# Neighbour lists of 40 in place of 32 for the max-pooling of a four-layer graph network

**Profiler page.** How to read it: one execution, slowest core, us unless ns; L and a number is a source line. 1 busy time by engine, 2 the same in 40 slices (tenths; PEclk the granted TensorE clock), 3 DMA queues, 4 the chain that set the end, 5 groups by cost and what they waited for, 6 DMA issues and landing times.

```text
span 1999.1 us, 32178 instructions
## 1 busy us (share of the span) xinstructions
PE 1316.2 (66%) x8485; PEld 861.0 (43%) x8485; DVE 1460.5 (73%) x3624; ACT 681.2 (34%) x1335; POOL 845.9 (42%) x909
## 2 busy tenths in 40 slices
PE   4899972045556555553586766349998776777677
PEld 3566651034445444442464444245555771111111
DVE  5899992278888888876578788582226425999998
ACT  3666610000000000001467777230001105766776
POOL 0000004267767777730146665300001007777755
PEclk9899995555555555555799899659997797888899
DMA  4899921032221112232213222300000213222211
GB/s 129 288 318 331 322 48 46 8 86 50 49 47 48 50 50 50 50 35 81 65 33 69 47 58 40 108 1 1 1 1 0 93 4 18 40 44 53 45 46 41
DMA packets 127400, 144.54 MB, mean 72 GB/s; under 512 B 25106, under 2 KB 110387, under 8 KB 126905
## 3 DMA queue, kind: packets, MB, share of 16 engines
q1 hardware_dynamic: 101472, 93.08, 15.8%
q0 software_dynamic: 25824, 50.18, 12.0%
HBM read 125.52 MB, written 17.66 MB: 72 GB/s over the span
## 4 chain that ended last, share of the span: by engine, by line
PE 32%; DVE 23%; issue 19%; DMA 8%; POOL 8%; DVEq 8%; ACT 1%; SPq 1%; ACTq 0%; POOLq 0%
PE ps L977 9%; PE ps L572 9%; PE ps L1032 4%; POOL arena L653 3%; DVE arena L1764 3%; PE ps L1128 3%; DVEq L1427 3%; PE ps L992 3%; DVE arena L1810 3%; DMA arena<-unit_rows,arena 2%; DVE arena L1770 2%; DVE ps L1419 2%; POOL sorted_lists L610 2%; POOL small L717 1%; POOL attended_rows L685 1%
## 5 line engine op out<-in xcount | busy, mean ns | idle before, releaser
L1032 PE MATMUL ps<-ident_bf,arena 128*128 128x128 bf16 x2272 | 268.0, 312 | 251.1 <-DVE small L1419 217.0
L1032 PEld LDWEIGHTS ps<-ident_bf,arena 128*128 128x128 bf16 x2272 | 230.8, 146 | 288.5 <-DVE small L1419 253.9
L632 POOL DMA_INDIRECT arena<-v_table,index_now x320 | 306.5, 958 | 103.9 <-issue 64.9
L1153 PE MATMUL ps<-arena 128*65 128x512 f32 x384 | 210.4, 676 | 47.4 <-DVE arena L1770 47.2
L708 POOL DMA_INDIRECT arena<-head_rows,arena x144 | 178.0, 1236 | 131.0 <-DVE arena L1759 80.5
L977 PE MATMUL ps<-arena,adj 128*128 128x385 bf16 x1024 | 211.3, 329 | 9.8 <-DVEq L1210 9.8
L653 POOL DMA_INDIRECT arena<-unit_rows,arena x144 | 138.8, 964 | 127.0 <-DVE arena L1573 49.8
L1251 DVE MAX8 arena<-ps 128x8 f32<-128x512 f32 x256 | 176.5, 690 | 8.9 <-PE ps L992 6.1
L1419 DVE CUSTOM_DVE_ANT_0 ps<-arena,ps,small 128x2048 f32<-128x2048 f32 x71 | 167.2, 2354 | 17.1 <-issue 13.2
L572 PE MATMUL ps<-arena,adj 128*128 128x384 bf16 x1024 | 170.0, 328 | 6.8 <-DVEq L1673 6.8
L1419 DVE CUSTOM_DVE_ANT_0 ps<-arena,ps 128x2048 f32<-128x2048 f32 x71 | 163.0, 2296 | 14.9 <-PE ps L1032 8.4
(11 more groups left out here) (267 smaller groups left out, 2239.9 us busy)
## 6 DMA issues: line engine op xcount, KB each, us to landing
arena<-adj_t SPq DMA_DIRECT2D x128, 512.0 KB, 5.3
arena<-v_table,index_now POOLq DMA_INDIRECT x320, 2.6
x_rows<-arena SPq DMA_DIRECT2D x2, 2048.0 KB, 11.4
arena<-unit_rows,arena POOLq DMA_INDIRECT x144
arena<-head_rows,arena POOLq DMA_INDIRECT x144
head_rows<-arena SPq DMA_DIRECT2D x1, 2112.0 KB, 6.7
unit_rows<-arena SPq DMA_DIRECT2D x1, 2096.0 KB, 7.1
v_table<-arena POOLq DMA_DIRECT2D x32, 64.0 KB, 4.6
```

The lines of the kernel that those rows point to most:

```text
L632: pool.indirect_dma_start(gathered[:, s % SLOTS, :], None, table, bass.IndirectOffsetOnAxis(index_now[:, s:s + 1].bitcast(U32), 0)).then_i ...
L1032: ins = nc.tensor.matmul(ps[:, 4 * half + t // 4, (t % 4) * P:(t % 4 + 1) * P], column[:, tt:tt + 1].to_broadcast([P, P]), ident_bf[:], st ...
L1153: ins = nc.tensor.matmul(ps[0:FH + 1, 4 + b * 2 + h, :], cp[:, t, h, :], work3[w][:, h, :], start=(t == 0), stop=(t == T - 1))
```

**Starting point.**

| | before |
|---|---|
| median of 3 runs | 2001.67 us (1999.88 to 2001.74) |
| the profiled execution, its own time | 2000.77 us |
| span of the profile | 1999.1 us |
| mean granted clock of TensorE | 0.764 |
| VectorE busy | 1460.5 us (73%) |
| TensorE busy | 1316.2 us (66%) |
| GpSimd busy | 845.9 us (42%) |
| gathers for the pooling (L632) | x320, 306.5 us busy, 103.9 us idle before |
| halves of dense rows (L1419) | x71 and x71, 167.2 and 163.0 us busy |
| maxima of 512 keys (L1251) | x256, 176.5 us busy, 8.9 us idle before |
| gathers for layers 1 and 3 (L653, L708) | x144 each |

**Reference program.**

```python
x = jax.random.normal(..., (4096, 128), jnp.float32)
w = (1.0 + jnp.arange(4096)) ** (-0.5);  w = w / w.mean()
pij = jnp.clip(0.00195312 * w[:, None] * w[None, :], 0.0, 1.0)
adj = (uniform(4096, 4096) < pij) | eye(4096)        # low node numbers have many neighbours

# layer 0
h = maximum(layernorm(x), 0)
out = maximum(adj @ (h @ weight) + bias, 0)
pooled[n] = max over m with adj[n, m] != 0 of out[m]  # 128 features each
x = x + pooled
# layer 1: softmax of masked cosines, P @ x;  layer 2: normalised adj @ x, times W, relu
# layer 3: two heads of graph attention, softmax of elu scores under a mask
```

**Modification.**

`KEEP` goes from 32 to 40: the lists are found in five rounds of eight (ten steps of `keep` to a tile, spread over the 8 column chunks), every table is as much wider, and a node may have up to 20 turns. The table that gives the tile of a turn has 640 entries in place of 512 and is made by two matmuls and two VectorE instructions. To fit in SBUF, areas move: four of the eight landing places of the gathers lie in the tile `late`, some small tiles in the arena or in `misc`, and the late loops of layers 1 and 3 (which run only beyond 72 turns) load their indices with a DMA.

```diff
-KEEP = 32
+KEEP = 40
 CLASSES = KEEP // 2 + 2
 ROW = KEEP // 2 + 1
+PAIRS = T * KEEP // 2
...
-        keys = view(25728, 4096, F32).rearrange("p (i k) -> p i k", k=KEEP)
+        keys = view(25728, T * KEEP * 4, F32).rearrange("p (i k) -> p i k", k=KEEP)
-        tmp = [view(b, 4096, I32) for b in (0, 4096)]
+        tmp = [view(b, T * KEEP * 4, I32) for b in (0, 5120)]
...
-        flat = view(65792, 4112, I32)
-        gathered = view(69904, SLOTS * 512, F32).rearrange("p (s f) -> p s f", f=F)
+        flat = view(65792, T * KEEP * 4 + 16, I32)
...
-        flat3 = view(67072, FAR * KEEP * 4, I32)
+        flat3 = view(67072, TURNS * 8, I32)
...
+        gathered = [view(70928 + s * 512, 512, F32) for s in range(SLOTS // 2)] + \
+                   [late[:, s * F:(s + 1) * F] for s in range(SLOTS // 2)]
...
-            sp.dma_start(flat3, flat_dram).then_inc(sem("flat_out"), 16)
+            sp.dma_start(flat3, flat_dram[:, 0:TURNS * 2]).then_inc(sem("flat_out"), 16)
...
-            nc.gpsimd.iota(turn_of, [[1, N // SLOTS]], base=0, channel_multiplier=0,
+            nc.gpsimd.iota(turn_of, [[1, PAIRS]], base=0, channel_multiplier=0,
...
-            nc.tensor.matmul(ps[:, 3, :], ones_bf[0:T, :].to_broadcast([T, P]), passed[0:T, :], start=True, stop=True).then_inc(sem("totals"), 1)
+            nc.tensor.matmul(ps[:, 3, :], ones_bf[0:T, :].to_broadcast([T, P]), passed[0:T, 0:NB], start=True, stop=True)
+            nc.tensor.matmul(ps[:, 4, 0:PAIRS - NB], ones_bf[0:T, :].to_broadcast([T, P]), passed[0:T, NB:PAIRS],
+                             start=True, stop=True).then_inc(sem("totals"), 1)
...
                     if not first:
-                        keep(i - 1, 1 - u, k)
+                        for at in range(k * 2 * (KEEP // 8) // CHUNKS, (k + 1) * 2 * (KEEP // 8) // CHUNKS):
+                            keep(i - 1, 1 - u, at)
...
-            c.up(nc.vector.tensor_scalar(turn_tile, ps[0:1, 3, :], float(T - 1), None, ALU.min))
+            c.up(nc.vector.tensor_scalar(turn_tile[:, 0:NB], ps[0:1, 3, :], float(T - 1), None, ALU.min))
+            c.up(nc.vector.tensor_scalar(turn_tile[:, NB:PAIRS], ps[0:1, 4, 0:PAIRS - NB], float(T - 1), None, ALU.min))
...
-                    nc.vector.tensor_tensor(tile(pooled, i), tile(pooled, i), gathered[:, s % SLOTS, :], ALU.max
+                    nc.vector.tensor_tensor(tile(pooled, i), tile(pooled, i), gathered[s % SLOTS], ALU.max
```

More of the change, by code:

```diff
@@ L135, in build @@
         adj_u8 = adj8[:].bitcast(U8)
-        arena = sb("arena", [P, 74000 // 4], F32)
+        arena = sb("arena", [P, 73936 // 4], F32)
         def view(at, nbytes, dt):
@@ L154, in build @@
         slots = view(65792, 512, F32).rearrange("p (b k) -> p b k", b=2)
-        keys = view(25728, 4096, F32).rearrange("p (i k) -> p i k", k=KEEP)
-        tmp = [view(b, 4096, I32) for b in (0, 4096)]
[L158 to L176, removed]
+        keys = view(25728, T * KEEP * 4, F32).rearrange("p (i k) -> p i k", k=KEEP)
+        tmp = [view(b, T * KEEP * 4, I32) for b in (0, 5120)]
+        tri = view(10240, 512, F32)
+        flag = view(10752, 128, F32)
+        cnt = view(10880, 128, F32)
+        seen = view(11008, 128, F32)
+        pos = view(11136, 128, I32)
+        posf = view(11264, 128, F32)
+        ids = view(11392, 128, I32)
+        turns = view(11520, 128, I32)
+        order = view(11648, 128, F32)
+        ends = view(11776, 128, F32)
+        top = view(11904, 128, F32)
+        word_id = view(12032, 128, F32)
+        last = view(12160, 4, F32)
+        last2 = view(12164, 4, F32)
+        busy = view(12168, 4 * (J - BLOCKS), F32)
+        block_no = view(12200, 4 * (J - BLOCKS), F32)
+        lists_out = view(12288, T * ROW * 4, I32).rearrange("p (i w) -> p i w", w=ROW)
+        turn_of = view(14976, PAIRS * 4, F32)
+        passed = view(17536, PAIRS * 2, BF16)
         CELLS = CLASSES * T
         spot = [CLASSES * g0 for g0, _, _ in GROUPS] + [CELLS]
-        member = view(16384, CELLS * 4, F32)
-        place = view(18688, CELLS * 4, F32)
+        member = view(18816, CELLS * 4, F32)
+        place = view(21632, CELLS * 4, F32)
         LIST_END = 16
@@ L185, in build @@
         pooled = view(16384, 16384, F32).rearrange("p (i f) -> p i f", f=F)
-        index = view(65792, 4096, I32)
-        flat = view(65792, 4112, I32)
-        gathered = view(69904, SLOTS * 512, F32).rearrange("p (s f) -> p s f", f=F)
-        sorted_rows = view(69904, T * ROW * 4, I32).rearrange("p (i w) -> p i w", w=ROW)
+        index = view(65792, T * KEEP * 4, I32)
+        flat = view(65792, T * KEEP * 4 + 16, I32)
+        sorted_rows = view(70928, T * ROW * 4, I32).rearrange("p (i w) -> p i w", w=ROW)
         vring = view(24704, 1024, F32).rearrange("p (b f) -> p b f", b=2)
@@ L210, in build @@
         x1_far = view(53632, FAR * 512, F32).rearrange("p (i f) -> p i f", f=F)
-        work = view(65792, 8192, F32).rearrange("p (b c) -> p b c", c=NB)
+        work = view(65728, 8192, F32).rearrange("p (b c) -> p b c", c=NB)
         w0s = view(66432, 512, F32)
@@ L226, in build @@
         x_block = view(65024, 2048, F32).rearrange("p (s f) -> p s f", f=F)
-        flat3 = view(67072, FAR * KEEP * 4, I32)
+        flat3 = view(67072, TURNS * 8, I32)
         RING = 5
         work3 = [view(b, 4096, F32).rearrange("p (h n) -> p h n", h=HEADS)
-                 for b in (0, 4096, 8192, 12288, 69632)]
+                 for b in (0, 4096, 8192, 12288, 69568)]
         sum3 = view(16384, (FAR + 1) * (F + 2) * 4, F32).rearrange("p (i c) -> p i c", c=F + 2)
@@ L257, in build @@
         zero_col = misc[:, 8:9]
-        row_top = misc[:, 31:35]
+        row_top = small[:, 256:260]
         trange = misc[:, 9:17]
@@ L263, in build @@
         s_col = misc[:, 25:27]
-        tneigh = view(73728, T * HEADS * 4, F32).rearrange("p (t h) -> p t h", h=HEADS)
-        control = sb("control", [P, 4, T], I32)
+        tneigh = view(73664, T * HEADS * 4, F32).rearrange("p (t h) -> p t h", h=HEADS)
+        control = sb("control", [P, 3, T], I32)
         row_ids = control[:, 2, :]
-        turn_tile = sb("turn_tile", [P, N // SLOTS], I32)[0:1, :]
-        index_now = sb("index_now", [P, BODY], I32)[:]
+        turn_tile = sb("turn_tile", [P, PAIRS], I32)[0:1, :]
+        index_now = view(49280, BODY * 4, I32)
+        index_late1 = view(65216, 8, I32)
+        index_late3 = view(67648, 8, I32)
         rows_flip = small[0:T, 0:P].bitcast(I32)
@@ L275, in build @@
         ones_col = misc[:, 30:31]
-        best = view(66304, 128, F32)
-        key_col = misc[:, 28:29]
+        best = view(30848, KEEP * 4, F32)
+        key_col = misc[:, 31:32]
         minus_one = misc[:, 29:30]
@@ L280, in build @@
         ones_bf = view(49216, 64, BF16)[:, 0:1]
-        grid = sb("grid", [P, GRID], F32)
+        grid = misc[:, 32:32 + GRID]
         part_self = parts[:, 0:HEADS * T].rearrange("p (h i) -> p h i", h=HEADS)
@@ L579, in _ @@
             nc.gpsimd.memset(ident[:], 0.0).then_inc(sem("id0"), 1)
-            nc.gpsimd.iota(grid[:], [[1, GRID]], base=0, channel_multiplier=0,
+            nc.gpsimd.iota(grid, [[1, GRID]], base=0, channel_multiplier=0,
                            allow_small_or_imprecise_dtypes=True).then_inc(sem("id0"), 1)
@@ L631, in gathers @@
                         wait_reg(pool, sem("used"), r * BODY + s + 1)
-                        pool.indirect_dma_start(gathered[:, s % SLOTS, :], None, table,
+                        pool.indirect_dma_start(gathered[s % SLOTS], None, table,
                                                 bass.IndirectOffsetOnAxis(index_now[:, s:s + 1].bitcast(U32), 0)
@@ L678, in _ @@
                     wait_reg(pool, sem("gain1"), s * 2)
-                    pool.dma_start(index_now[:, 0:2], flat_dram[:, bass.ds(s * 2, 2)]).then_inc(sem("far_index"), 16)
+                    pool.dma_start(index_late1[:, 0:2], flat_dram[:, bass.ds(s * 2, 2)]).then_inc(sem("far_index"), 16)
                     wait_reg(pool, sem("far_index"), s * 16 - (TURNS1 - 1) * 16)
                     for k in range(2):
-                        fetch(landed1[:, k, :], table1, index_now[:, k:k + 1], "late1")
+                        fetch(landed1[:, k, :], table1, index_late1[:, k:k + 1], "late1")
             for i in range(FAR):
@@ L728, in _ @@
                     wait_reg(pool, sem("gained"), s * 2 + 1)
-                    nc.gpsimd.tensor_copy(index_now[:, 0:2], flat3[:, bass.ds(s * 2, 2)]).then_inc(sem("late_index"), 1)
-                    wait_reg(pool, sem("late_index"), s - (TURNS - 1))
+                    pool.dma_start(index_late3[:, 0:2], flat_dram[:, bass.ds(s * 2, 2)]).then_inc(sem("late_index"), 16)
+                    wait_reg(pool, sem("late_index"), s * 16 - (TURNS - 1) * 16)
                     for k in range(2):
-                        land(s, k, index_now[:, k:k + 1], "late")
+                        land(s, k, index_late3[:, k:k + 1], "late")
             pool.wait_ge(sem("sum3"), 2)
```

(2 more changed lines are left out.)

**Predicted.** VectorE was to limit the list finding at 7.45 us a tile, GpSimd the gather rounds. Terms 13 + 3 + 20.8 - 12.6 gave plus 24 us: 2025 us, range 2003 to 2032.

**Effect.** The kernel now needs 0.54% more time.

The changed kernel takes 2012.58 us (median of 6 runs, 2009.23 to 2015.97) where the kernel before takes 2001.49 us beside it (6 runs): 11 us slower, ratio 1.0054 with a 95% interval of 1.0039 to 1.0069. The forecast was 2025 us: the direction was right, and the rise of 24 us more than twice the measured one.

The account below looks back on a forecast made before the run.

Parts of the forecast that it names:

- the list finding: While the lists are found: VectorE becomes the limit at 7.45 us a tile, plus 0.4 us on 32 tiles, 13 us.
- the two added steps: List finding: a fifth round adds two list steps, partly hidden under the maxima, estimated at 0.6 us a tile.
- a step that waits: List finding before the change: a list step alone, waiting for the one before it, takes 0.39 us.
- the 21st round: Gather rounds: four more turns need one more round, bound by GpSimd at 5.19 us for four gathers: plus 20.8 us.
- the start value: Gather rounds: turns summed over the tiles before the change, between 153 and 160, estimated from the degrees as 159.
- the growth of four: Gather rounds: the head tile's lists grow from 16 to 20 turns, four more in the sum.
- fewer dense rows inside the rounds: Gather rounds: bound by GpSimd whatever VectorE has beside them, so fewer dense rows there save nothing.
- those behind them: Five dense rows behind the last round disappear; the pooled rows' load still waits for stores: minus 12.6 us, not 27.
- the tables: Preparing tables of 1280 columns in place of 1024 adds about 3 us.

**Why the prediction was wrong in size and right in direction.**

**The main cause.** The fifth round makes a tile of 128 nodes cost 8.00 us in place of 7.06 us while the lists are found, and this pushes the end of that stage back by 31.0 us. TensorE, which set the pace before, now waits for VectorE. Found and thrown away, with 71 dense rows as before, the fifth round cost 27.6 us (2031.75 against 2004.16 us for the same kernel with four rounds found). What the longer lists save behind it, above all 16 of the 71 dense rows, gave back 19.2 us, and the wider tables and moved areas took about 3 us: 11 us slower.

**Sized too low: the list finding, 13 us forecast, 31 us measured.** The prediction took VectorE as full (right: 0.2 us to spare on a tile) and gave the two added steps 0.6 us together, because part of their latency would hide under the maxima of 512 keys. This is the step that failed: where they stand, nothing hides. (6.82 + 0.6 is 7.42 us, and not the 7.45 that it went on with.) A tile without the loop's edge needs 7.79 us where VectorE alone needed 6.82 us: 0.97 us. (The loop's edge is the place where a loop of two tiles turns round.) The spacing in the timeline says what they are made of. Before the change there was one step to each chunk, with a maximum of 512 keys between it and the next step, so that it had long been finished when the next step needed it. These lines are of the kernel before, chunk 3 of a tile: the step and behind it the bias of the aggregation and the next maximum.

```profile
219.85 0.21 DVE L1244 MATCH_REPLACE8 arena<-arena 128x64 f32<-128x64 f32 x1
219.98 0.28 DVE L1225 TENSOR_TENSOR arena<-arena 128x128 f32<-128x128 f32 x1
220.18 0.69 DVE L1251 MAX8 arena<-ps 128x8 f32<-128x512 f32 x1
```

The next instruction starts 0.13 us after the step, while the step's 0.21 us are still running. In the changed kernel two chunks hold two steps each, the second of which needs the first (timeline, chunk 3, then chunk 7 and the edge to the next tile):

```profile
303.63 0.21 DVE L1250 MATCH_REPLACE8 arena<-arena 128x64 f32<-128x64 f32 x1
303.99 0.23 DVE L1248 MAX8 arena<-arena 128x8 f32<-128x64 f32 x1
304.13 0.27 DVE L1231 TENSOR_TENSOR arena<-arena 128x128 f32<-128x128 f32 x1
...
299.59 0.21 DVE L1248 MAX8 arena<-arena 128x8 f32<-128x64 f32 x1
299.96 0.18 DVE L1242 COPY arena<-arena 128x40 f32 x1 [0.17 <-DVE arena L1248]
300.19 0.70 DVE L1257 MAX8 arena<-ps 128x8 f32<-128x512 f32 x1
```

Here the dependent step starts 0.36 and 0.37 us after its forerunner, not 0.13, and the next maximum 0.23 us behind the copy, where it had been 0.07 us (286.79 to 286.86 in the trace before). Chunk 3 grew by 0.37 us, chunk 7 by 0.54 us (0.37 + 0.23 where 0.07 was, with the maximum in front at 0.61 and 0.60 us), the others by 0.06 us: 0.97 us in all. Read from the spacing alone, 0.23 + 0.24 + 0.16 = 0.63 us are waits and some 0.3 us the steps themselves. With the same ten steps set so that none stands right behind the one that it needs, a tile took 7.24 us, which makes it 0.55 us of waits and 0.42 us of steps. The stage then ended 21 us earlier than in the changed kernel, and the kernel took 1994.56 us, 0.4% faster than before the change (ratio 0.9959, 0.9945 to 0.9973). The forecast had the number for a step that waits (0.39 us) in hand, but it hadn't checked in which chunks `range(k * 10 // 8, (k + 1) * 10 // 8)` puts two steps side by side, nor that the copy would come to stand right behind a step, which makes a third wait. In the mean over all tiles the growth is from 7.06 to 8.00 us, 0.94 us: 0.73 us from the old mean of 7.06 us, which was TensorE's pace, to 7.79 us, and 0.22 us for the loop's edge, 0.44 us on every second tile (8.23 against 7.79 us). Before the change VectorE paid 0.22 us at the edge (copy to maximum 0.29 us in place of 0.07), inside TensorE's pace.

The Trainium skill's page "VectorE: DVE Perf Modes", section "Rules for kernel authors", says to minimise the number of operations and not the semaphores, since the flush between two operations comes in any case. This trace does not bear out that waits are free: an operation that waits for its direct forerunner starts 0.36 us after it, one that doesn't 0.13 us, and the same operations with the same semaphores in another order made the kernel 18 us faster. The Trainium skill's page "Perfetto Trace Analysis", section "Per-engine timelines", has the shown end of a VectorE instruction at the acknowledged write, behind the point where the next one may begin; the trace agrees, with starts 0.13 us apart of instructions shown as 0.21 us long.

**Wrong: the 21st round, 20.8 us forecast, 0 measured.** The forecast said that the tiles need 159 turns before and four more after, which asks for a 21st round. The step that failed is the start value. Counted from the adjacency matrix of this input, it is 155 turns before and 159 after: the growth of four, from 16 to 20 turns in the tile with the longest lists, was right. The forecast had 159 for before, from expected degrees, and 163 doesn't fit 20 rounds of 8 while 159 does. The page's x320 only bounded it between 153 and 160; 153 to 156 was as open as the rest. With one round of filler gathers (all of the table's zero row) added the changed kernel took 28.5 us longer, of which GpSimd's issue was some 20 us.

**Right in kind: fewer dense rows inside the rounds save little, those behind them much less than their own time.** The rounds from the second group's first gather (628.02 and 662.00 us) to the last took 229.4 us before and 228.4 us after, although VectorE had 11 of the 16 rows, of about 5.4 us each, less to do there; the other five had stood behind the last round. The load of the pooled rows came closer to the last store by 14.0 us, forecast 12.6 (its own terms, 896.1 less the sum of 879.8, 1 and 2.5, make 12.8). Not forecast: the first store follows the last gather after 5.15 us in place of 8.33 us. These 3.2 us go with the filler gathers at the end of the last round, which all fetch the table's zero row: 155 turns leave five of 160 to filler, 159 leave one. In the kernel before, the last two gathers took 7.0 us from issue to landing, against a median of 2.6 us; in the changed kernel VectorE's last maximum, which waits for the last gather's rows, starts 4.0 us after its issue. It is not the dense half beside them that holds the store up. With the fifth round found and thrown away, so with 71 dense rows and 155 turns, VectorE's last maximum in front of the store is

```profile
898.52 0.29 DVE L1439 TENSOR_TENSOR arena<-arena,late 128x128 f32 x1 [0.17 <-DMA late<-v_table,arena]
```

and its gather had been issued at 891.18 us. With the 1.0 us of the rounds this is 18.2 us, and the same run confirms it from the other side: it took 19.2 us more than the changed kernel. 55 nodes stayed dense, forecast 50: 49 with more than 40 neighbours, and 6 with more than eight in one chunk of 512.

**Right in size, not in place: the tables, 3 us.** With four rounds found and all tables for 40 the kernel took 3 us longer. In the changed kernel only 1.3 us of it lie in the making of the tables (110.5 and 111.8 us from the last copy to the first gather), where the forecast had all 3; another 1.7 us came in during the far rounds (195.3 and 196.9 us), with the moved areas or the wider tables. Which of them does it stays open.

Together: 13 + 3 + 20.8 - 12.6 = 24 was forecast; the traces give 31.0 + 3.0 - 18.2 = 15.8 us at the load of the pooled rows and 11 to 13 us at the end. Two large errors of opposite sign, 18 us too low and 21 us too high, all but cancel, and that the total came no further off than 13 us is luck: with the list finding alone put right the same sum gives 42 us, with the 21st round alone put right 3 us. What is left is 5.6 us that the give-back was priced too low, and 3 to 5 us behind the load.

**What to carry to other kernels.**

Where an engine is full but for a few per cent, an added instruction costs its spacing, and a dependent one also the wait for the one in front of it: write down the order in which the loop will issue them, and put independent work between two that depend on each other. What a smaller number of slow cases gives back is read at the wait that they end, here the load behind the last store, and not from their own 5.4 us each. And where work comes in rounds of fixed size, count it for the actual input before pricing another round: the count of rounds in a page hides up to a round of room. The filler of an unfilled round isn't free either.

**What the runs showed of the hardware that was not expected.**

- VectorE, small operations of 64 keys: 0.13 us from start to start when the next one is independent, 0.36 to 0.37 us when it waits for the one before it, though the wait is on its own engine's semaphore.
- Gathers in which all 128 partitions fetch the same row of a table in DRAM are slower than ones with mixed rows. Issued 1.27 us apart, they let VectorE's maxima start only 1.7 us apart in the mean, so the delay piles up: with 2 such gathers at the end of the last round the last rows were there 4.0 us after their issue, with 10 of them (the kernel before) after 7.1 us, and with 18 of them (one round of filler added) the median was 11.8 us, against 2.5 us for the gathers of the whole run. The queue's share of the 16 DMA engines' time was 91% from 900 to 922 us there, and 20% from 840 to 862 us in the same run, with less data moved. Whether it is the one row or the one bank behind it that holds them up was not tested.
